# LoRA's low-rank matrices and O's scales transferred in two parts, and one low half moved on GpSimd

### What is the reference?

```python
mod = (silu(c) @ wmod).reshape(8, 6, 1, 512)   # sa, ca, ga, sb, cb, gb; ga, gb clamped to |g| >= 0.25
h = layernorm(x) * (1 + ca) + sa
def lin(x, W, A, B): return x @ W.T + (x @ A.T) @ B.T        # W = NF4[codes] * scales
attn = (lin_q(h) + lin_k(h) + lin_v(h)) / 3
x1 = h + lin_o(attn)
d = lin_down(silu(lin_gate(x1)) * lin_up(x1))                # 1792 hidden columns
x = x + ga * (x1 + d)
h = layernorm(x) * (1 + cb) + sb
x = x + gb * ((silu(h @ Wg.T) * (h @ Wu.T)) @ Wd.T)          # 1792 hidden columns, f16 weights
```

### Which lines change?

LoRA's rows come in two transfers: columns 0 to 511 (attention's) early, and 512 to 1471 (the MLP's) behind `load_codes_a(2)`. VectorE splits the second part after `clip_a(1, 2)`. Its four stores are issued behind `load_x(3)`, and VectorE's wait ahead of `ln_modulate(0, 0)` is for all six stores. O's scales are loaded for tile 0, tile 1, and tiles 2 and 3 by themselves, the last behind the modulation's weights. On GpSimd the low half of batch 1 waits for the last products of tile 3.

```diff
-            sp.dma_start(lora_raw, lora).then_inc(lora_in, 16)
+            sp.dma_start(lora_raw[:, 0:LA], lora[:, 0:LA]).then_inc(lora_in, 16)
             load_scales_o(0, 1)
             load_wmod(0)
             load_wmod(1)
             load_codes_a(1)
-            load_scales_o(1, 4)
+            load_scales_o(1, 2)
             sp.wait_ge(lora_split, 2)
             for a, src in ((0, lora_hi), (1, lora_lo)):
-                sp.dma_start(lora_dram[a, 0:AT_TILES].rearrange("(p c) -> p c", c=LC), src[:, 0:LC])\
+                sp.dma_start(lora_dram[a, 0:AT_TILES].rearrange("(p c) -> p c", c=LC)[:, 0:LA], src[:, 0:LA])\
                     .then_inc(lora_out, 16)
-                sp.dma_start(lora_dram[a, AT_TILES:AT_TILES + R * MT * 384].rearrange("(p n) -> p n", n=768),
-                             src[0:112, LC:LW]).then_inc(lora_out, 16)
             load_codes_a(2)
-            sp.wait_ge(lora_out, 64)
+            sp.dma_start(lora_raw[:, LA:LW], lora[:, LA:LW]).then_inc(lora_more, 16)
+            sp.wait_ge(lora_out, 32)
             sp.wait_ge(lora_clear, 3)
...
             load_codes_a(3)
             for n in range(4, 6):
                 load_wmod(n)
+            load_scales_o(2, 4)
             load_x(2)
             load_x(3)
+            sp.wait_ge(lora_split, 4)
+            for a, src in ((0, lora_hi), (1, lora_lo)):
+                sp.dma_start(lora_dram[a, 0:AT_TILES].rearrange("(p c) -> p c", c=LC)[:, LA:LC], src[:, LA:LC])\
+                    .then_inc(lora_out, 16)
+                sp.dma_start(lora_dram[a, AT_TILES:AT_TILES + R * MT * 384].rearrange("(p n) -> p n", n=768),
+                             src[0:112, LC:LW]).then_inc(lora_out, 16)
+            sp.wait_ge(lora_out, 96)
             for g, (a, b) in enumerate(((0, 0), (1, 0), (0, 1))):
...
             ln_normalise(1, 1)
+            pool.wait_ge(sq_used, NF * 4)
             ln_low(1, 1, hT)
...
-                if u < 2:
+                if u < 3:
                     dve.wait_ge(sco_in[u], 32)
...
+            def split_lora(part, done):
+                dve.tensor_scalar(lora_hi[:, part], lora_raw[:, part], LS, None, ALU.mult).then_inc(lora_split, 1)
+                dve.wait_ge(lora_split, done + 1)
+                dve.scalar_tensor_tensor(lora_lo[:, part], lora_raw[:, part], LS, lora_hi[:, part],
+                                         ALU.mult, ALU.subtract).then_inc(lora_split, 1)
             dve.wait_ge(lora_in, 16)
-            dve.tensor_scalar(lora_hi, lora_raw, LS, None, ALU.mult).then_inc(lora_split, 1)
-            dve.wait_ge(lora_split, 1)
-            dve.scalar_tensor_tensor(lora_lo, lora_raw, LS, lora_hi, ALU.mult, ALU.subtract).then_inc(lora_split, 1)
+            split_lora(slice(0, LA), 0)
...
             clip_a(1, 2)
+            dve.wait_ge(lora_more, 16)
+            split_lora(slice(LA, LW), 2)
             product_a(1, 0)
...
             mod_second()
-            dve.wait_ge(lora_out, 64)
+            dve.wait_ge(lora_out, 96)
             dve.wait_ge(modT_ready, 2)
             ln_modulate(0, 0)
```

More of the change, by code:

```diff
@@ L176, in ln_bank @@
             return bank[6:8]
-        ident_ready, cond_in, cs_ready, lora_in, lora_clear, lora_split, lora_out, put_attn, put_mlp = map(
-            sem, ["ident_ready", "cond_in", "cs_ready", "lora_in", "lora_clear", "lora_split", "lora_out",
+        ident_ready, cond_in, cs_ready, lora_in, lora_more, lora_clear, lora_split, lora_out, put_attn, put_mlp = map(
+            sem, ["ident_ready", "cond_in", "cs_ready", "lora_in", "lora_more", "lora_clear", "lora_split", "lora_out",
                   "put_attn", "put_mlp"])
@@ L190, in adaln_kernel @@
         tail_used, sq_half, half_used = map(sem, ["tail_used", "sq_half", "half_used"])
-        sco_in = [sem("sco_in0"), sem("sco_in1")]
+        sco_in = [sem(f"sco_in{n}") for n in range(3)]
         codes_in = [sem("codes_in0"), sem("codes_in1")]
@@ L217, in wait @@
             eng.wait_ge(s, value)
-        LC, AT_TILES = 704, P * 704
+        LA, LC, AT_TILES = 512, 704, P * 704
         lora_row = [lora_dram[a, 0:AT_TILES].rearrange("(r q c) -> r q c", r=R, q=8) for a in range(2)]
@@ L268, in load_scales_o @@
                                  scales_o[h:h + 1, first * H:last * H].partition_broadcast(64)
-                                 .rearrange("p a n -> p (a n)")).then_inc(sco_in[int(first > 0)], 16)
+                                 .rearrange("p a n -> p (a n)")).then_inc(sco_in[first], 16)
             sp.dma_start(csT.rearrange("p k b -> p (k b)"), cond).then_inc(cond_in, 16)
```

### What does the profiler show before the change?

How to read it: one execution, slowest core, us unless ns; L and a number is a source line. 1 busy time by engine, 2 the same in 40 slices (tenths; PEclk the granted TensorE clock), 3 DMA queues, 4 the chain that set the end, 5 groups by cost and what they waited for, 6 DMA issues and landing times.

```text
span 864.7 us, 12103 instructions
## 1 busy us (share of the span) xinstructions
PE 842.8 (97%) x3938; PEld 392.5 (45%) x3938; DVE 464.5 (54%) x580; ACT 384.4 (44%) x459; POOL 236.2 (27%) x175
## 2 busy tenths in 40 slices
PE   4899999999999999999999999999999999999998
PEld 4434544444444444444444444444444444444443
DVE  5999857877777565577777168862121222122112
ACT  8897955777777000477777201123203303311320
POOL 2364813222222000222222224433303302311320
PEclk9999999999999999999999999999999999999999
DMA  8894022244433622122220526760120001002001
GB/s 305 336 233 122 1 74 72 69 105 103 98 93 86 159 98 84 38 74 73 74 72 11 209 57 140 150 152 0 30 85 8 1 36 36 0 12 61 0 0 49
DMA packets 57164, 73.54 MB, mean 85 GB/s; under 512 B 38160, under 2 KB 40080, under 8 KB 55600
## 3 DMA queue, kind: packets, MB, share of 16 engines
q1 hardware_dynamic: 57136, 73.18, 30.0%
HBM read 59.81 MB, written 4.96 MB: 75 GB/s over the span
## 4 chain that ended last, share of the span: by engine, by line
PE 92%; DMA 2%; ACT 2%; DVE 2%; SPq 1%; issue 1%; POOL 0%; POOLq 0%; DVEq 0%; ACTq 0%
PE bank L1329 22%; PE bank L1124 18%; PE bank L1125 18%; PE bank L1123 18%; PE lora_bank L1345 10%; PE bank L1117 2%; PE lora_bank L1148 1%; DMA lora_split<-hidden_region 1%; PE lora_bank L1193 1%; ACT scratch_region L576 1%; ACT dequant_region L539 1%; DMA weights_region<-gates 1%; DMA z_region<-in_codes_a 0%; PE bank L1184 0%; PE lora_bank L1151 0%
## 5 line engine op out<-in xcount | busy, mean ns | idle before, releaser
L466 POOL TENSOR_TENSOR hidden_region<-scratch_region,hidden_region 128x512 f32 x112 | 147.1, 1314 | 501.9 <-ACT hidden_region L595 501.9
L987 DVE SCALAR_TENSOR_TENSOR scratch_region<-bank,scratch_region 128x512 f32<-128x512 f32 x112 | 77.3, 691 | 234.8 <-PE bank L1329 146.1
L1329 PE MATMUL bank<-x_region,dequant_region 128*128 (+1 forms) x896 | 194.0, 379 | 0.0
L539 ACT ACTIVATE dequant_region<-dequant_region 128x1536 f32<-128x1536 f32 (+1 forms) x117 | 175.7, 1542 | 3.5 <-DVE dequant_region L741 1.4
L1123 PE MATMUL bank<-x_region,weights_region 128*128 128x512 f16 x448 | 169.8, 379 | 0.0
L1124 PE MATMUL bank<-x_region,weights_region 128*128 128x512 f16 x448 | 169.8, 379 | 0.0
L1125 PE MATMUL bank<-x_region,weights_region 128*128 128x512 f16 x448 | 169.8, 379 | 0.0
L595 ACT ACTIVATE hidden_region<-scratch_region 128x512 f32 (+1 forms) x112 | 70.4, 629 | 195.8 <-DVE scratch_region L987 195.8
L1329 PEld LDWEIGHTS bank<-x_region,dequant_region 128*128 x896 | 87.6, 98 | 105.8 <-issue 0.3
L1345 PE MATMUL lora_bank<-down_weights_region,hidden_region 128*128 128x512 f16 x448 | 97.5, 379 | 0.9 <-DVE weights_region L1079 0.9
L1123 PE MATMUL bank<-down_weights_region,hidden_region 128*128 128x512 f16 x224 | 84.9, 379 | 0.0
(11 more groups left out here) (136 smaller groups left out, 769.3 us busy)
## 6 DMA issues: line engine op xcount, KB each, us to landing
dequant_region<-in_scales_m SPq DMA_DIRECT2D x28, 384.0 KB, 5.3
z_region<-in_codes_m SPq DMA_DIRECT2D x9, 768.0 KB, 6.6
z_region<-in_x SPq DMA_DIRECT2D x8, 512.0 KB, 4.4
weights_region<-in_x SPq DMA_DIRECT2D x16, 256.0 KB, 2.6
dequant_region<-gates SPq DMA_DIRECT2D x16, 256.0 KB, 6.5
weights_region<-gates SPq DMA_DIRECT2D x16, 256.0 KB, 3.9
out<-weights_region SPq DMA_DIRECT2D x16, 256.0 KB, 2.0
down_weights_region<-in_codes_m SPq DMA_DIRECT2D x5, 768.0 KB, 6.3
```

The source lines that it names most:

```text
L466: pool.tensor_tensor(dst[:, 1], hidden_row[:, s], dst[:, 0], ALU.subtract).then_inc(hid_lo, 1)
L539: act.activation(dst, dst, ACT.Square, bias=bias, scale=scale).then_inc(sq_ready, 1)
L987: dve.scalar_tensor_tensor(hidden_row[:, s], up_bank[s], scale, hidden_row[:, s], ALU.mult, ALU.mult)\
L1329: last = pe.matmul(bk.rearrange("p (t n) -> p t n", t=4), F_gu[:, 2 * i + s, g, k * P:(k + 1) * P], h2T[:, bass.ds(4 * tg, 4), a, k], star ...
```

### What were the times without the change?

| | us |
|---|---|
| median of three runs | 867.29 (866.84 to 867.83) |
| the profiled execution's own time | 866.57 |
| its span | 864.7 |
| TensorE busy | 842.8 (97%) |
| VectorE / ScalarE / GpSimd busy | 464.5 / 384.4 / 236.2 |
| TensorE busy in 0 to 29 us | 13.79 |
| TensorE busy in 29 to 62 us | 31.74 |
| TensorE busy in 62 to 98 us | 35.49 |

### Did it help?

The edit cost 0.83% of the run time.

The changed kernel takes 873.75 us (median of 4, 872.96 to 875.45), the kernel before 867.07 us beside it: ratio 1.0083, 95% interval 1.0071 to 1.0096. It is slower by 6.7 us. The profiled execution took 874.02 us, its span is 872.2 us.

A forecast was written before the change was run, and what follows sets the result against it. Bound at the front by LoRA's DRAM round trip, then by VectorE's chain; a 6.5 to 7 us later resume, with 0 to 0.5 us gained at the tail, gives about +6.2 us: 873.5 us, range 869.0 to 876.5.

The forecast's parts named there:

- The main cause: Ahead of batch 0's modulation VectorE waits for all six stores, four issued behind x of batches 2 and 3; stalls about 9 us.
- the terms given for that: Late stores' landing: loads of x at 52 to 54, queue 4 us earlier, scales 1.4 us more, stores 1 to 3 us.
- the modulation's delay: On VectorE at batch 0: it resumes 6.5 to 7 us later than the 44.70 us of before.
- The sum: VectorE's shift passes in series to TensorE's first x1 products and is not given back; with the tail's gain, about +6.2 us.
- GpSimd's move: At the tail, batch 1's low half leaves VectorE's four products (4.41 us) undisturbed; TensorE's folds fill that time: 0 to 0.5 us.
- The gain kept in reserve: Late stores overtake the loads or land before 44.7; the front's 2.7 us gain stands: 864.6 us; faster by over 0.2%: 0.13.
- The attention's stores: In the first round trip at the front, stores land 3 to 4 us earlier, and with them the attention pieces.

### Why was the prediction right, and what it missed?

Forecast were 873.5 us, range 869.0 to 876.5, and slower with a chance of 0.82; measured are 873.75 us against 867.07. The kernel is slower because VectorE stood 8.43 us until LoRA's late stores had landed: of the 7.48 us by which the folded matrix comes later, 5.39 are the delay that this wait handed to TensorE, and 2.09 are TensorE's lower clock behind it.

- **The main cause was foreseen.** VectorE, ahead of batch 0's modulation, waits for all of LoRA's stores, and the four late ones are issued behind 4.7 MB of loads, two loads of x with 20.7 us to landing among them. VectorE stood 8.43 us. With the wait alone moved to where the stored bytes are overwritten, and the queue unchanged, the kernel took 865.47 us, against 866.45 of the kernel before beside it: the loss of 6.7 us is gone. With the stores alone issued earlier they landed in 6 to 7 us, and the wait was gone too. The Trainium skill ("DMA: Bandwidth & Descriptors", Queues, rings and completion order) says that each DMA engine takes descriptors in ring order; the landing times here agree in the main, as the late stores took 13 to 18.6 us, but one of them, as far as the profile tells them apart, landed at 47.2 us, ahead of the last load of x at 49.2.
- **Its size was estimated a little too large.** The stores were put at 51 to 52 us (the terms given for that, 52 to 54, less 4, and 1.4 and 1 to 3 more, add up to 50.4 to 54.4) and the modulation's delay at 6.5 to 7; measured are 50.35 us and 5.68 (50.38 - 44.70). At the release of TensorE by the product of tile 2 the delay was 5.39 (66.73 - 61.34), so it was handed on nearly whole.
- **A term was missing: TensorE's clock.** The sum took the delay to the first x1 products as it was. But TensorE was idle for 5.28 us in the stall, then ran 10.7 us at a mean granted clock of 0.56, with f16 products 0.42 us apart in place of 0.21, the lower of its two levels (1.2 GHz). From the six products that add tile 2 to the first copy of the folded matrix it took 17.88 us against 15.79 before, 2.09 more: 5.39 + 2.09 = 7.48, the whole delay of that copy. With batch 1's transposes repeated to fill the stall, the clock stayed at 1.00, the stretch took 15.60 us, and the time was 870.19 us. The Trainium skill ("TensorE: Matmul & The Clock Gate", Part 1) puts it as "the default state is throttled, and activity releases the throttle"; this trace agrees: half rate behind the idle time, full again from 71.4 us.
- **The two errors cancel.** About 6.2 us was the sum, and 6.7 the result, with a delay about 1 us shorter than forecast and 2 us of clock that were not in it. The close figure is in part luck.
- **GpSimd's move was judged rightly.** Batch 1's low half, moved behind the last products, was given 0 to 0.5 us. Alone, in the kernel before, it measured 866.38 against 866.45 us. The four tail products did fall, from 4.41 to 2.48 us, but TensorE has work all through that time: before the change it was busy for 10.70 of the 10.70 us from 62.0 to 72.7.
- **The gain kept in reserve was too large.** Without the stall 864.6 us was forecast, 2.7 us faster; measured with the wait moved are 865.47 against 866.45, and the interval includes no change. The attention's stores were read back from 18.73 us on in place of 23.41, 4.7 earlier where 3 to 4 was estimated, but from there to TensorE's start on the pieces it took 7.6 us in place of 5.8 (26.37 against 29.23). Then TensorE waits 2.08 us for GpSimd to normalise batch 0, and the modulation starts 1.6 us earlier (43.12), not 2.7.

### What carries over to other kernels?

Before a transfer is split and its late part put behind others, list who waits for it, and what lies ahead of it in its queue: a wait that was free when the bytes went early can become the longest of the stage. Ask then what the wait protects. Batch 0's high half does not overwrite the split, as was said of the kernel before: in `hidden_region` `lora_hi` starts at byte 8192 and `lora_lo` at 12288, and a batch of `hT` takes 4096 bytes of each partition, so batches 2 and 3 alone lie over them. Moving the wait to just ahead of these took the stall of 8.43 us away, and with it the loss. A stall that leaves TensorE idle is to be priced with the slower products behind it, not by its length alone.

### What did the runs show of the hardware?

- A transfer can take longer to issue behind queued loads. The four late stores took SyncE 2.13 to 3.94 us each to issue in the changed kernel, from 28.61 to 39.97 us; issued from 27.15 us on, ahead of 4.7 MB of loads, they took 0.33 to 0.67 us each.
- Being ready earlier can cost clock. With the stores issued earlier, TensorE was ready sooner and waited 2.67 us, in place of 1.03, for a product that came when it had before the change. Its clock was then 0.54 in 61.3 to 64.5 us, the six products took 4.28 us in place of 2.84, and the kernel was 0.13% slower than before. With the wait moved, executions at a mean clock of 1.000 and of 0.998 stood about 2.5 us apart; which products were slower there is not shown.
